# One ring of four PSUM banks for attention's side products, moved side work in the feed forwards, and other maxima and masks in the second layer

**Trace summary.** How to read it: one execution, slowest core, us unless ns; L and a number is a source line. 1 busy time by engine, 2 the same in 40 slices (tenths; PEclk the granted TensorE clock), 3 DMA queues, 4 the chain that set the end, 5 groups by cost and what they waited for, 6 DMA issues and landing times. The chain is left out here.

```text
span 2187.0 us, 28376 instructions
## 1 busy us (share of the span) xinstructions
PE 1911.8 (87%) x8231; PEld 1371.2 (63%) x8231; DVE 1310.0 (60%) x2918; ACT 1113.0 (51%) x2102; POOL 908.3 (42%) x756
## 2 busy tenths in 40 slices
PE   5789889888898888897798999789999899997997
PEld 3566566566565556564576777667676677674676
DVE  4566656766676656763666555556457457544664
ACT  2587656676576656666332222147455455464221
POOL 3476646666466646665000000235345355342010
PEclk8799999999999999999899999689999999998999
DMA  2001001010111101001300003000000000002000
GB/s 92 20 21 45 31 26 50 30 41 21 48 34 36 36 20 50 31 31 56 100 22 1 1 0 119 1 1 12 11 21 17 16 10 20 21 11 77 11 20 19
DMA packets 37242, 67.41 MB, mean 31 GB/s; under 512 B 13040, under 2 KB 15984, under 8 KB 36592
## 3 DMA queue, kind: packets, MB, share of 16 engines
q1 hardware_dynamic: 37104, 65.77, 9.5%
HBM read 62.46 MB, written 2.88 MB: 30 GB/s over the span
## 5 line engine op out<-in xcount | busy, mean ns | idle before, releaser
L1364 POOL TENSOR_TENSOR a_probs_l<-a_probs,a_probs_h 128x512 fp32r<-128x512 f32 x320 | 425.4, 1334 | 332.8 <-ACT a_probs L1435 164.9
L1364 POOL TENSOR_TENSOR lent_high<-a_probs,lent_high 128x512 fp32r<-128x512 f32 x160 | 207.9, 1299 | 284.6 <-ACT a_probs L1435 180.1
L1433 ACT ACTIVATE a_probs_h<-a_score 128x512 fp32r<-128x512 f32 x320 | 191.8, 599 | 237.0 <-PE a_score L1799 232.2
L1435 ACT ACTIVATE a_probs<-a_score 128x512 f32<-128x512 f32 x480 | 285.6, 595 | 19.2 <-POOL lent_high L1364 16.0
L1602 DVE TENSOR_REDUCE a_mcol<-a_top 128x2 f32<-128x512 f32 (+3 forms) x272 | 172.0, 655 | 103.9 <-PE a_top L1768 63.3
L519 ACT ACTIVATE f_sg<-f_gate 128x512 f32<-128x512 f32 x88 | 52.7, 598 | 303.5 <-PE f_gate L700 303.5
L1764 PE MATMUL a_top<-a_keyh,a_qa 128*128 128x512 f32 (+3 forms) x512 | 167.8, 405 | 34.5 <-DVE a_mcol L1597 33.8
L1359 POOL TENSOR_TENSOR a_rot<-a_rot,a_crossed 128x512 f32<-128x512 f32 (+2 forms) x160 | 157.0, 987 | 84.6 <-DVE a_crossed L1553 84.1
L1597 DVE CUSTOM_DVE_ANT_0 a_top<-a_top,layer_mask_row 128x384 f32<-128x384 f32 (+1 forms) x256 | 158.0, 640 | 46.8 <-PE a_top L1764 41.7
L1444 ACT ACTIVATE a_drow<-a_pv 1x512 f32<-1x512 f32 x192 | 113.1, 589 | 123.8 <-PE a_pv L1812 119.5
L111 POOL TENSOR_TENSOR f_out_rstd<-f_out_var,all_minus_half 128x4 f32<-128x4 f32 x10 | 13.0, 1304 | 380.3 <-DVE f_out_var L106 380.3
(11 more groups left out here) (245 smaller groups left out, 4737.5 us busy)
## 6 DMA issues: line engine op xcount, KB each, us to landing
a_rtile<-a_recips SPq DMA_DIRECT2D x120, 128.0 KB, 2.9
f_stage<-in_f_weights SPq DMA_DIRECT2D x22, 384.0 KB, 3.3
a_wq_raw<-in_a_query SPq DMA_DIRECT2D x16, 512.0 KB, 3.5
t_wo<-in_a_out SPq DMA_DIRECT2D x16, 512.0 KB, 3.5
t_wo<-a_recips SPq DMA_DIRECT2D x56, 128.0 KB, 2.9
a_rowsums<-a_drow SPq DMA_DIRECT2D x192, 2.0 KB
t_out<-a_recips SPq DMA_DIRECT2D x4, 512.0 KB, 5.9
t_out<-in_a_wo SPq DMA_DIRECT2D x1, 2048.0 KB, 7.9
```

The lines of the kernel that those rows point to most:

```text
L1364: nc.gpsimd.tensor_tensor(probs_l[:, i % 2, :], probs[:, i % WHOLE, :], probs_h[:, i % 3, :].bitcast(F32), ALU.subtract).then_inc(lows_rea ...
L1433: nc.scalar.activation(probs_h[:, i % 3, :], score[i % 2][:], ACT.Exp, scale=scale)
L1435: nc.scalar.activation(probs[:, i % WHOLE, :], score[i % 2][:], ACT.Exp, scale=scale).then_inc(probs_ready, 1)
```

**Timings so far.**

| quantity | value |
|---|---|
| median time (3 runs) | 2185.35 us (2183.85 to 2188.71) |
| the profiled execution: time, span | 2188.83 us, 2187.0 us |
| busy over the span: TensorE, VectorE, ScalarE, GpSimd | 1911.8, 1310.0, 1113.0, 908.3 us |
| mean granted TensorE clock | 0.945 of full speed |
| first layer: attention, feed forward | about 0 to 1040 us, 1040 to 1370 us |
| second layer: preparation, attention, feed forward | about 1370 to 1430 us, 1430 to 2010 us, 2010 to 2187 us |
| second layer, mask matmuls of 128 columns (L1768) | 256, 0.23 us each as shown |
| second layer, VectorE's plain maximum of 512 / 384 columns (L1602) | 685 / 552 ns |
| first layer, VectorE's masking maximum of 512 / 384 columns (L1597) | 708 / 572 ns |
| first layer, accumulator read behind each masking maximum | 137 ns |

**Reference program.**

```python
x = x + layernorm(L0_attn(layernorm(x)))   # 32 heads of 64, 8 key heads, causal, rotary; low-rank keys and values
x = x + layernorm(L0_ffn(layernorm(x)))    # 8 experts of 176, top 2 by a softmax router, plus a shared part of 352
x = x + layernorm(L1_attn(layernorm(x)))   # latent attention: 16 heads, 64 latent + 64 rotary key features, causal
x = x + layernorm(L1_ffn(layernorm(x)))    # silu(x Wg) * (x Wu), 1024 wide, then Wd

scores = where(causal, einsum(q, k) * scale, finfo.min)
out = softmax(scores) @ v                  # then the output projection
```

**Modification.**

- Attention of both layers: the two rings of two banks become one ring of four. Maxima, transposes and projections take its banks in the order of the steps, and a step waits for the step four before it. Each section's number of steps is filled up to a multiple of four with small transposes.
- Second layer: rows of 384 and 512 keys are masked by VectorE within the maximum; rows of 128 and 256 keys get one mask matmul of 512 columns per bank instead of one of 128 columns per head.
- Second layer: the maxima rows are held as two bf16 rows (value and remainder), made by two VectorE instructions and moved by two DMAs; the matmul that subtracts them has 2 rows in bf16 instead of 128 rows in fp32r.
- Feed forwards: a table says at which tile, and at which of seven places within it, each side step is put.

```diff
+PLACES = {
+    True: {"center": (0, 1), "norm": (1, 1), "xT": (2, 6), "routerT": (3, 4), "logits": (4, 2),
+           "share": (5, 0), "rank": (6, 1), "even": (2, 2), "combine": (8, 6), "yT": (3, 0),
+           "y_center": (3, 2), "residual": (4, 1), "c_scale": (4, 1), "c_oproj": (4, 6),
+           "c_yT": (9, 1), "c_residual": (13, 1)},
+    False: {"center": (0, 1), "norm": (1, 2), "xT": (2, 0), "yT": (2, 4), "y_center": (3, 4),
+            "residual": (4, 1), "c_scale": (2, 3), "c_oproj": (4, 2), "c_yT": (6, 4), "c_residual": (7, 1)},
+}
...
-        return [lambda h=h: add("top", p, q, tuple(range(h, h + per)), ring="top")
+        return [lambda h=h: add("top", p, q, tuple(range(h, h + per)), ring="m")
...
-        if (count["m"] + (2 if latent else TT + 2)) % 2:
-            add("even", ring="m")
+        while count["m"] % 4:
+            add("even", count["m"] % 4, ring="m")
...
-        mrow = m.sb("mrow", [P, 2, HPAIR, P], F32R)
+        mrow = m.sb("mrow", [P, 2, HPAIR, P], BF16 if latent else F32R)
+        MROWS = 2 if latent else 1
...
-        misc = [m.ps(f"misc{i}", [P, 512]) for i in range(2)]
-        topb = [m.ps(f"top{i}", [P, 512]) for i in range(2)]
+        misc = [m.ps(f"misc{i}", [P, 512]) for i in range(4)]
...
                     if kind == "top":
-                        dve.wait_ge(top_ready, item("top", i) + 1)
+                        dve.wait_ge(misc_ready, item("m", i) + 1)
-                        if not latent and len(heads) == 1:
+                        if len(heads) == 1:
...
+                        if latent:
+                            nc.vector.tensor_copy(high_row, maxima).then_inc(rows_high, 1)
+                            dve.wait_ge(rows_high, item("topT", rows) + 1)
+                            nc.vector.tensor_tensor(low_row, maxima, high_row, ALU.subtract).then_inc(misc_free, 1)
...
-                        shared = not latent and len(heads) > 1
+                        shared = len(heads) > 1
                         if shared:
-                            nc.tensor.matmul(topb[i % 2][:], w["identb"][:],
+                            nc.tensor.matmul(misc[i % 4][:], w["identb"][:],
                                              at(w["mask_row"], 4 * P - n, (0, len(heads)), (1, n)), start=True, stop=False)
...
-                            if latent:
-                                ins = nc.tensor.matmul(topb[i % 2][:, (c + 1) * n - P:(c + 1) * n], w["identb"][:],
-                                                       w["mask_row"][:], start=False, stop=True)
...
-                                     (w["minus_one"][:], shift)]
+                                     (w["minus_one"][0:MROWS], shift[0:MROWS])]
...
+                        for r in range(MROWS):
+                            row, staged = mrow[MROW + r:MROW + r + 1, q % 2, :, :], mrow[MT, q % 2, r, :]
+                            if not latent:
+                                row, staged = row.bitcast(F32), staged.bitcast(F32)
+                            sp.dma_start(row.rearrange("p h n -> p (h n)"), staged).then_inc(m_moved[q % 2], 16)
```

More of the change, by code:

```diff
@@ L222 @@
 AHEAD = 5
+PLACES = {
+    True: {
+        "center": (0, 1),
+        "norm": (1, 1),
+        "xT": (2, 6),
+        "routerT": (3, 4),
+        "logits": (4, 2),
+        "share": (5, 0),
+        "rank": (6, 1),
+        "even": (2, 2),
+        "combine": (8, 6),
+        "yT": (3, 0),
+        "y_center": (3, 2),
+        "residual": (4, 1),
+        "c_scale": (4, 1),
+        "c_oproj": (4, 6),
+        "c_yT": (9, 1),
+        "c_residual": (13, 1),
+    },
+    False: {
+        "center": (0, 1),
+        "norm": (1, 2),
+        "xT": (2, 0),
+        "yT": (2, 4),
+        "y_center": (3, 4),
+        "residual": (4, 1),
+        "c_scale": (2, 3),
+        "c_oproj": (4, 2),
+        "c_yT": (6, 4),
+        "c_residual": (7, 1),
+    },
+}
 def feed_forward_steps(nt, moe):
@@ L257, in add, with carried_out, opening, leaving @@
             items += ring
[L259 to L264, removed]
+        def carried_out(name):
+            if name == "c_oproj":
+                for k in range(KD):
+                    add("c_oproj", k, ring=True)
+            elif name == "c_yT":
+                for c in range(2):
+                    add("c_yT", c, ring=True)
+                add("c_center")
+            else:
+                add(name)
+        def opening(name):
+            if name == "xT":
                 for k in range(KD):
                     add("xT", k, ring=True)
[L267 to L274, removed]
+            elif name in ("routerT", "logits", "combine", "even"):
+                add(name, ring=True)
+            else:
+                add(name)
+        def leaving(name):
+            if name == "yT":
+                for c in range(2):
+                    add("yT", c, ring=True)
+            else:
+                add(name)
+        def beside(t, slot):
+            for name, place in PLACES[moe].items():
+                if name in ("yT", "y_center", "residual"):
+                    if end_at is not None and place == (t - end_at + 2, slot):
+                        leaving(name)
+                elif name.startswith("c_"):
+                    if first and place == (t, slot):
+                        carried_out(name)
+                elif begin_at is not None and place == (t - begin_at, slot):
+                    opening(name)
         def down(t):
@@ L281, in build @@
         if tiles[0] == 0:
-            begin(0)
+            opening("center")
             add("weights", 0)
-            begin(1)
+            opening("norm")
+            opening("xT")
             add("c_recip")
@@ L287, in build @@
                 add("router")
-                begin(2)
+                opening("routerT")
+                opening("logits")
                 add("project", 0)
                 add("weights", 1)
-                begin(3)
+                opening("share")
                 add("project", 1)
                 add("table")
-                begin(4)
+                opening("rank")
+                opening("combine")
             else:
@@ L297, in build @@
         for t in tiles:
[L298 to L312, removed]
+            beside(t, 0)
             if t >= 2:
                 add("low", t - 2)
+            beside(t, 1)
             if not (moe and tiles[0] == 0 and t < 2):
@@ L318, in build @@
                 add("weights", t + 2)
-            if t == end_at:
-                for c in range(2):
-                    add("yT", c, ring=True)
+            beside(t, 2)
             if moe:
                 add("spread", t, ring=True)
+            beside(t, 3)
             add("product", t)
+            beside(t, 4)
             if t >= 1:
                 add("high", t - 1)
+            beside(t, 5)
             if t >= 2:
                 down(t - 2)
[L329 to L332, removed]
+            beside(t, 6)
         if tiles[-1] == nt - 1:
@@ L338, in build @@
             down(nt - 1)
[L339 to L342, removed]
+            leaving("yT")
+            leaving("y_center")
+            leaving("residual")
         counts[len(counts)] = items
@@ L954, in attention_steps @@
     steps = []
-    count = {"m": 0, "top": 0, "unit": 0, "evac": 0, "rope": 0, "high": 0, "wquery": 0, "topT": 0}
+    count = {"m": 0, "unit": 0, "evac": 0, "rope": 0, "high": 0, "wquery": 0, "topT": 0}
     assert prep is None or prep == ((4, 12) if latent else (2, 4))
@@ L1044, in attention_steps @@
         run(part)
-    assert count["m"] % 2 == 0 and count["top"] % 2 == 0
+    assert count["m"] % 4 == 0
     prologue, before = steps, dict(count)
@@ L1159, in last @@
             return last_item(steps, s, kind, *args)
-        return last_item(body, len(body), kind, *args) - count["top" if kind == "top" else "m"]
+        return last_item(body, len(body), kind, *args) - count["m"]
     scale = w["scale"]
@@ L1229, in attention @@
             crs = m.sb("crs", [P, TT])
-        pause = m.sb("pause", [P, 3])
+        pause = m.sb("pause", [P, 6])
         set_up = m.sem("set_up")
@@ L1260, in attention @@
         if latent:
+            rows_high = m.sem("rows_high")
             c_link = m.sem("c_link")
@@ L1294, in moves @@
         def moves(s, p, q):
-            return 16 * ((s * NPAIR + p) * 2 + q // 2 + 1)
+            return 16 * MROWS * ((s * NPAIR + p) * 2 + q // 2 + 1)
         def split_keys(h):
@@ L1345, in section @@
                         if latent:
[L1346 to L1349, removed]
+                            nc.gpsimd.memset(w["minus_one"][0:MROWS], -1.0)
+                            nc.gpsimd.memset(w["mask_row"][:, 0:3 * P], 0.0).then_inc(set_up, 1)
                         nc.gpsimd.memset(Vh[:, :, :, 64:128].bitcast(F32), 1.0).then_inc(set_up, 1)
@@ L1390, in section @@
                         act.wait_ge(misc_ready, item("m", i) + 1)
-                        bank = misc[i % 2]
```

(53 more changed lines are left out.)

27 lines of the change are left out of this document (12 added, 15 removed).

**Outcome.** New time over old: 0.9678, so faster.

| | before | after |
|---|---|---|
| median time | 2187.03 us (4 runs, 2183.85 to 2189.18) | 2116.94 us (4 runs, 2112.81 to 2118.88) |
| ratio | | 0.9678, 95% interval 0.9656 to 0.9700 |
| profiled execution: time, span | 2188.83, 2187.0 us | 2118.88, 2117.1 us |
| TensorE busy, mean granted clock | 1911.8 us, 0.945 | 1895.8 us, 0.954 |
| VectorE busy | 1310.0 us | 1322.2 us |

What follows compares the result with a forecast made beforehand. The prediction took TensorE to bound the kernel where the change acts, in both layers' attention. It summed 2,185 - 18 (masks) - 22 (ring) - 3 (side steps) = 2,142 us, with 2,110 to 2,172 us as the range.

Steps and rivals of the forecast that it cites:

- The side of the change: Whole kernel: faster at 0.86, the same at 0.05, slower at 0.09.
- The side steps: Both feed forwards: moved steps give more distance between VectorE's results and TensorE's use, counted as 3 us.
- the ring: First layer's attention: clusters of maxima and transposes run four banks ahead instead of two, cutting TensorE's waits, counted as 22 us.
- the masks: Second layer's attention: 48 masks of 512 columns replace 256 of 128, TensorE loses 22 us, 18 counted as gained.
- the narrow rows: Second layer's subtracting matmul: keeps its 512 columns; narrower maxima rows shorten only its hidden weight load, no gain counted.
- VectorE's extra work: Second layer: 20 us over 128 maxima, perhaps 10 us for 32 more row subtractions, to some 380 of 610 us.
- The way to the other side: Common ring: first layer keeps its waits, second takes some 30 us, feed-forward steps collide; 2,200 us, slower at 0.09.

**Why the total held although its largest terms missed.**

The forecast was 2,142 us, between 2,110 and 2,172; the measured 2,117 us lies inside, 25 us lower. It was a sum of three gains: 22 us from one ring of four PSUM banks for attention's side products, 18 us from cheaper masks, 3 us from the side steps' new places in the feed forwards, and nothing for the narrower maxima rows. The side of the change was right; the terms were not. The side steps brought 46 us more than counted, the ring 14 and the masks 11; the narrow rows cost 26 us, and the parts overlap by 18 us. That misses of this size left only 25 us in the total is luck.

**The main cause: the feed forwards' side steps, counted as 3 us, are worth 49 us.** This is the step that failed most. With only their places put back, the kernel took 2,165.9 us instead of 2,116.9, and the stretch of the first layer's feed forward 348.6 us instead of 312.4. Before, TensorE stopped there at some twenty places: 2.5 to 2.7 us ahead of two down products, 2.7 to 3.1 us for the router's weights in each of three loops, 0.6 to 2 us for the normalised x. After, over the loops, TensorE is busy in 249.75 us of 250. The prediction looked for waits in the attention and put a number on the feed forwards without a row of their own. One row of that stretch would have shown 322.5 us with 289.0 busy and a clock of 0.95: 33 us lost to stops and some 16 us to the clock, in loops whose matmuls depend on VectorE only through steps that can be moved. Moving one of them back, so that the transposes of the router's weights stand right behind the instruction that makes them, took 2,134.8 us: three stops of 3.3 to 3.7 us came back, each with a clock of 0.66 over 5 us around it.

**The narrower maxima rows, said to shorten only a hidden weight load, cost 26 us.** The prediction put this term at nothing, and its sign was wrong. The matmul that subtracts the row maxima, with 2 weight rows, starts 0.33 us after its forerunner and holds the next back to 0.32 us, against 0.23 us each for 128 rows. With 128 rows of bf16, most of them zero, the kernel took 2,090.7 us and the pitch was 0.23 us again, so it is the row count and not the type. The Trainium skill, page "TensorEngine Tiling (Array Packing)", section "Key Properties", says that a change of the tiling mode drains TensorE; the traces agree with a stop of about 0.1 us on either side of the narrow matmul, though no run shows that the 2-row matmul is such a change. The Trainium skill, page "TensorE: Matmul & The Clock Gate", section "LDWEIGHTS (loading the stationary operand)", says that the load's time goes by its columns and not by its rows: here 2 rows take 0.09 us and 128 rows of bf16 0.10 us, which agrees. What was lost lies not in the load's length but in when loads start: behind the load of 128 rows the next weights start to load after 0.02 us, 0.21 us ahead of their matmul, and behind the narrow load only after 0.32 us, together with their matmul.

**The masks, forecast to take 22 us of matmuls off TensorE with 18 us gained, are worth 29 us, and mostly by another way.** With one small mask matmul per head again the kernel took 2,146.1 us. Counted from its first score product, the second layer's attention took 584.4 us instead of 555.9, at a clock of 0.96 instead of 1.00. The clock, which the sum had left out, is about 20 us of the 29; the saved matmuls, less the idle time that took their place, brought some 10 us where 18 were counted. VectorE's extra work was sized rightly for the maxima (44.0 + 34.8 + 17.4 us against 42.3 + 33.5 us, the estimate was 20 more) and for the additional row subtractions (9.0 us, the estimate was 10).

**The ring, counted as 22 us in the first layer, is worth 36 us, 18 of them there.** With two rings of two banks the kernel took 2,153.2 us. Under a third of the waits for banks was a fair guess for that layer: such waits of 34 + 17 + 14 us in its attention mostly go, but score products then wait 22 us for the maxima rows' DMA instead of 7 and 17 us for exponentials instead of none, and the mean clock of that stretch falls from 0.97 to 0.95, some 0.02 x 944 = 19 us by these rounded means. TensorE reaches the next constraint earlier; why the clock is lower was not tried. The other half of the ring's worth, 6 us in the second layer's start and 13 us in its attention, was not counted, since the sum took the ring for a matter of the first layer.

**The way to the other side** was that one late maximum would hold back everything behind it in a common ring, so that the first layer would keep its waits. The waits for an emptied bank nearly vanish instead (34 us ahead of maxima before, 8 us ahead of other steps after), so that did not happen.

Put back one at a time, the parts are worth 49 + 36 + 29 - 26 = 88 us, and together they brought 70. They overlap by some 18 us; each term is a difference of medians whose executions lie 4 to 17 us apart, so the 18 is rough. Where they overlap was not tried; the clock in the second layer's attention, 0.98 before and 1.00 after, can be won back only once, which is one likely place.

**What to carry to other kernels.**

Look at every stretch by itself, with its idle time and its granted clock, before deciding where the change acts: a loop with short stops can lose twice, as this one did with 33 us idle and 16 us of clock, and a side step can be moved some tiles behind the instruction that feeds it, where the buffers last that long. Judge matmuls by the distance of their starts, not by their durations. Do not shrink a matmul's weight rows to 2 within a stream of 128-row matmuls; pad them with zeros, which was worth 26 us here.

**What the runs showed of the hardware.**

A 2-row bf16 matmul among 128-row ones cost 0.10 us ahead of it and 0.09 us behind it, with its duration unchanged at 0.39 us; the first layer's 65-row matmuls cost nothing like it, with distances of 0.22 and 0.25 us, as a unit of the kernel before shows:

```profile
79.02 0.39 PE L1799 MATMUL a_score<-a_qa,a_keyh 128*128 128x512 f32 x1
79.24 0.40 PE L1799 MATMUL a_score<-a_mrow,a_keyl 65*128 65x512 f32 x1
79.49 0.39 PE L1799 MATMUL a_score<-all_mask_k,all_identb 128*128 128x512 bf16 x1
```

Behind the 2-row load the next weights started to load after 0.32 us, behind one of 128 rows after 0.02 us, in the median of 160 each.

Stops of TensorE of 2.7 to 3.7 us were followed by 3.4 us at 1.2 GHz, in the loops of the kernel before and again in the kernel with one step moved back. That is read from windows like this one around a stop of 2.72 us in the kernel before: a mean of 0.66 over 5 us is 3.4 us at half the clock and 1.6 us at the full one.

```profile
1194.00:1199.00 5.00, 4.11 (x14) 3.25 (x15) 2.72 (x6) 0.54 (x2) 0.00 (x0) 0.66 0.00 0
```

The clock was also lower, 0.96 against 1.00, in a stretch with less idle time (16 against 22 us) but 256 small mask matmuls in it; what in them does that stays open.
